# Graph kernel, first layer: four result banks for the column products, weighing and scan in halves of 16 features, index lists loaded ahead of the store

**Profiler page.** The page is one execution under the profiler, slowest core; times in us unless marked ns, Lnnn a source line. Parts: engine busy times, 40 slices in busy tenths (PEclk is TensorE's granted clock), DMA queues, the critical chain, the costliest instruction groups (busy, mean ns, idle before and its releaser), DMA issues.

```text
span 7858.3 us, 73466 instructions
## 1 busy us (share of the span) xinstructions
PE 5231.1 (67%) x24220; PEld 3679.0 (47%) x24220; DVE 5385.7 (69%) x8839; ACT 2932.1 (37%) x4377; POOL 5567.0 (71%) x5870
## 2 busy tenths in 40 slices
PE   0008899999999999967746666555565665655553
PEld 0008888888888888853322222222222222222222
DVE  8436666766666676666557777777777777777772
ACT  0004444443444444335633333433333333333431
POOL 6777777777777777745357777777777777777776
PEclk9999999999999999988866666666666666666665
DMA  4412121121112112129955555555555555555552
GB/s 107 115 46 54 48 60 48 48 59 48 47 48 59 48 47 59 47 64 383 397 181 164 165 165 165 165 164 167 166 167 165 165 165 165 165 164 165 170 167 57
DMA packets 387440, 992.41 MB, mean 126 GB/s; under 512 B 169270, under 2 KB 215395, under 8 KB 366452
## 3 DMA queue, kind: packets, MB, share of 16 engines
q0 software_dynamic: 239520, 522.99, 26.4%
q1 hardware_dynamic: 147539, 464.72, 15.8%
HBM read 590.84 MB, written 395.35 MB: 125 GB/s over the span
## 4 chain that ended last, share of the span: by engine, by line
DVE 30%; PE 24%; POOL 21%; DMA 11%; issue 10%; ACT 4%; DVEq 0%; POOLq 0%; SPq 0%; ACTq 0%
PE ps L1074 22%; POOL arena L741 20%; DVE arena L1635 9%; DMA arena<-layer_rows,edge_row_index 6%; DMA layer_rows<-arena 3%; DVE arena L1402 3%; DVE arena L1597 2%; DVE aggregate_nodes L1595 2%; DVE arena L1630 2%; DVE ps L1394 1%; DVE h_nodes L1629 1%; ACT arena L907 1%; DVE aggregate_nodes L1428 1%; POOL dst_score_at_starts L777 1%; PE ps L1162 1%
## 5 line engine op out<-in xcount | busy, mean ns | idle before, releaser
L741 POOL DMA_INDIRECT arena<-layer_rows,edge_row_index x5364 | 5083.6, 948 | 1837.2 <-issue 1664.3
L1074 PE MATMUL ps<-part_high,onehot 128*128 128x396 f32 (+1 forms) x4896 | 1800.6, 368 | 227.3 <-DVE aggregate_nodes L1428 222.7
L1074 PE MATMUL ps<-part_low,onehot 128*128 128x396 f32 (+1 forms) x4896 | 1774.8, 363 | 0.0
L1162 PE MATMUL ps<-arena,weights_and_zeros 128*128 128x384 bf16 (+1 forms) x2144 | 829.1, 387 | 1196.5 <-ACT aggregate_nodes L993 1196.5
L1074 PEld LDWEIGHTS ps<-part_high,onehot 128*128 128x128 f32 x4896 | 954.4, 195 | 294.7 <-DVE aggregate_nodes L1428 145.0
L1074 PEld LDWEIGHTS ps<-part_low,onehot 128*128 128x128 f32 x4896 | 957.3, 196 | 38.5
L1428 DVE TENSOR_TENSOR aggregate_nodes<-ps,aggregate_nodes 128x429 f32<-128x429 f32 x816 | 491.4, 602 | 666.1 <-PE ps L1074 662.2
L1635 DVE COPY_PREDICATED arena<-ps,arena 128x3072 f32<-128x3072 uint32 (+2 forms) x405 | 904.2, 2233 | 29.3 <-DVE arena L1597 1.8
L1162 PEld LDWEIGHTS ps<-arena,weights_and_zeros 128*128 128x128 bf16 x2144 | 236.9, 110 | 1439.5 <-ACT aggregate_nodes L993 1231.8
L1162 PE MATMUL ps<-h_nodes,weights_and_zeros 128*128 128x384 bf16 (+1 forms) x2144 | 824.7, 385 | 0.0
L1162 PE MATMUL ps<-weights_and_zeros 128*128 128x384 bf16 (+1 forms) x2144 | 818.4, 382 | 0.0
(11 more groups left out here) (290 smaller groups left out, 7823.2 us busy)
## 6 DMA issues: line engine op xcount, KB each, us to landing
layer_rows<-arena SPq DMA_DIRECT2D x98, 1601.5 KB, 8.2
layer_scans<-weights_and_zeros SPq DMA_DIRECT2D x134, 768.0 KB, 4.1
arena<-layer_rows,edge_row_index POOLq DMA_INDIRECT x5364, 2.9
layer_scans<-arena SPq DMA_DIRECT2D x52, 1054.0 KB, 4.2
y_in_h_at_starts<-weights_and_zeros SPq DMA_DIRECT2D x52, 1023.0 KB
weights_and_zeros<-y_in_h_at_starts SPq DMA_DIRECT2D x134, 396.0 KB, 4.0
layer_rows<-weights_and_zeros SPq DMA_DIRECT2D x49, 64.0 KB
edge_row_index<-row_of_edge SPq DMA_DIRECT2D x134, 12.0 KB
```

The source lines that it names most:

```text
L741: pool.indirect_dma_start(tile, None, table, bass.IndirectOffsetOnAxis(ap=index, axis=0)) \
L1074: ins = nc.tensor.matmul(found[col % 2][:, :, 0:wide], onehot[n % 2][:, a, c * P:(c + 1) * P], part_of_low(i, a), start=a == 0 and i == 0, ...
L1162: ins = nc.tensor.matmul(found1[e][:, 0:wide * D], onehot1[:, a, e * P:(e + 1) * P], rows, start=a == 0 and i == 0, stop=a == LOWS - 1 and ...
```

**Starting point.**

- Time, median of 3 (lowest to highest): 7868.15 us (7864.96 to 7870.71)
- The profiled execution's own time: 7860.15 us
- Its span: 7858.3 us
- Granted TensorE clock, mean: 0.816
- Busy share PE, PEld, DVE, ACT, POOL: 67%, 47%, 69%, 37%, 71%

**Computes.**

```python
src = jnp.concatenate([_s, _d, _loop]); dst = jnp.concatenate([_d, _s, _loop])
_o = jnp.argsort(dst, stable=True); src = src[_o]; dst = dst[_o]
...
def _L0_gnn_ref(h, attn_w, src, dst):
    N, d = h.shape                       # 12500, 32
    s_src = h @ attn_w[:d]
    s_dst = h @ attn_w[d:]
    e = s_src[src] + s_dst[dst]
    e = jnp.where(e >= 0, e, LEAKY_SLOPE * e)
    m = jax.ops.segment_max(e, dst, num_segments=N)
    ex = jnp.exp(e - m[dst])
    denom = jax.ops.segment_sum(ex, dst, num_segments=N)
    alpha = ex / denom[dst]
    out = jax.ops.segment_sum(h[src] * alpha[:, None], dst, num_segments=N)
    return out
...
h = jnp.maximum(_layernorm(x, axis=-1), 0.0)
x = x + _L0_gnn_ref(h, L0_gnn_attn_w, src, dst)
h = jnp.maximum(_layernorm(x, axis=-1), 0.0)
x = x + _L1_gnn_ref(h, ...)
```

**Change tried.** Four things change, all in the first layer. The result banks of `find` go from two to four (DEEP): banks 2 and 3 join 6 and 7. To make room, the product tile `b0t` shrinks from 32 to 16 features, so weighing and scan each run twice, on 16 features, in the same two banks; they now stand behind picks 0, 1, 2 and 3 of an iteration, the ready semaphores fire with the second half. The starting column of `b0t` is copied by each half instead of in `scores0`. In `store0` the load of the index list of group g + 4 stands ahead of the wait for ScalarE's copy of group g, with waits of its own: the gathers of group g landed, and the first pick of group g done.

```diff
--- before.py
+++ after.py
@@ -74,6 +74,8 @@
 BATCHES0 = COLS0 // BATCH
 HT = HIGHS + HIGHS % 2
 TAIL0 = 6
+DH = D // 2
+DEEP = 4
 EPS = 1e-5
 assert 2 * (GROUPS - NB + 1) == J and PB == 2 * R8 and CN % 2 == 0 and GROUPS1 % 2 == 0 and 0 < KT < K1
 assert J == LOWS * (HIGHS - 1) + TALL and COLS0 % BATCH == 0 and 2 * BATCH <= PC - AHEAD0 + 1 and HIGHS <= NS
@@ -343,13 +345,13 @@
         hrow = by_column[:, 0:T].bitcast(u32)
         z0p = by_column[:, 0:T]
         rest = by_column[0:D + 1, 0:WC]
-        b0t = by_column[:, 0:D * (K + 1)].rearrange("p (c k) -> p c k", k=K + 1)
-        assert D * (K + 1) <= 4 * 512
+        b0t = by_column[:, 0:DH * (K + 1)].rearrange("p (c k) -> p c k", k=K + 1)
+        assert DH * (K + 1) <= 2 * 512
         codes = ps[:, 4, 0:BATCH * P // 2].bitcast(fp16)
         neg0p, slope0 = (ps[:, 5, i * K:(i + 1) * K] for i in range(2))
         sum0 = ps[:, 5, 2 * K:3 * K + 1]
         x0b = sum0[:, 1:]
-        found = [ps[:, 6 + i, 0:HT * FP].rearrange("p (c a) -> p c a", a=HT) for i in range(2)]
+        found = [ps[:, i, 0:HT * FP].rearrange("p (c a) -> p c a", a=HT) for i in (2, 3, 6, 7)]
         zp = ps[:, 0:2, :].rearrange("p b c -> p (b c)")[:, 0:Y * (K1 + 1)].rearrange("p (c k) -> p c k", k=K1 + 1)
         msp = zp
         zp_tail = ps[:, 0:2, :].rearrange("p b c -> p (b c)")[:, 0:Y * (KT + 1)].rearrange(
@@ -621,9 +623,12 @@
             r0_c = r0_d.rearrange("(p t) c -> p t c", t=T)
 
             def store0(b, g, turn):
+                if g + NB < GROUPS:
+                    sp.wait_ge(s_g0[b], 16 * (K + KP * (turn - 1)))
+                    if turn > 1:
+                        sp.wait_ge(s_picked, (g - NB) * PC + 1)
+                    sp.dma_start(idx[:, b, :], src_c[:, bass.ds((g + NB) * K, K)]).then_inc(s_idx0[b], 16)
                 sp.wait_ge(s_r0, g + 1)
-                if g + NB < GROUPS:
-                    sp.dma_start(idx[:, b, :], src_c[:, bass.ds((g + NB) * K, K)]).then_inc(s_idx0[b], 16)
                 sp.dma_start(r0_c[:, bass.ds(g * K, K), :], r0).then_inc(s_r0_d[b], 16)
                 sp.wait_ge(s_r0_d[b], 16 * turn)
                 sp.sem_inc(s_r0_free, 1)
@@ -1066,12 +1071,12 @@
 
             def find(col):
                 n, c = col // BATCH, col % BATCH
-                if col >= 2:
-                    pe.wait_ge(s_picked, col - 1)
+                if col >= DEEP:
+                    pe.wait_ge(s_picked, col - DEEP + 1)
                 for a in range(LOWS):
                     wide = HT if a < TALL else HIGHS - 1
                     for i in range(PARTS0):
-                        ins = nc.tensor.matmul(found[col % 2][:, :, 0:wide], onehot[n % 2][:, a, c * P:(c + 1) * P],
+                        ins = nc.tensor.matmul(found[col % DEEP][:, :, 0:wide], onehot[n % 2][:, a, c * P:(c + 1) * P],
                                                part_of_low(i, a), start=a == 0 and i == 0,
                                                stop=a == LOWS - 1 and i == PARTS0 - 1)
                 ins.then_inc(s_found, 1)
@@ -1377,7 +1382,6 @@
                 u, b, at = g % NB, g % 2, bass.ds(g * K, K)
                 done(v.tensor_scalar(neg0p, cont[:, at], BIG, -BIG, ALU.mult, ALU.add))
                 v.tensor_copy(neg0, neg0p)
-                v.tensor_copy(b0t[:, :, 0], r0t[:, 0:D, K])
                 v.tensor_copy(sum0[:, 0:1], r0t[:, D, K:K + 1])
                 v.wait_ge(s_g0[u], landed0(g))
                 done(v.tensor_tensor(e0, g0[u][:, :, S0], sdst_e[:, at], ALU.add))
@@ -1389,19 +1393,35 @@
                 done(v.tensor_tensor(tm0, m0[:, b, 0:K], neg0, ALU.add))
                 v.tensor_tensor(d0[:, 0:K], tm0, m0[:, b, 1:K + 1], ALU.subtract).then_inc(s_d0, 1)
 
-            def weigh0(g):
+            def weigh0(g, half):
+                at = slice(half * DH, (half + 1) * DH)
+                rows = g0[g % NB][:, :, H0 + half * DH:H0 + (half + 1) * DH]
+                v.tensor_copy(b0t[:, :, 0], r0t[:, at, K])
                 v.wait_ge(s_x0, g + 1)
-                v.tensor_tensor(by_edge(b0t), g0[g % NB][:, :, H0:H0 + D], spread(x0b, [P, K, D]), ALU.mult) \
-                    .then_inc(s_g0_free, 1)
-                v.wait_ge(s_g0_free, g + 3)
-
-            def scan0(g):
-                if g > 0:
-                    v.wait_ge(s_r0, g)
-                v.tensor_tensor_scan(r0t[:, D, :], x0x[:, D, :], sum0, 0.0, ALU.mult, ALU.add)
-                v.tensor_tensor_scan(flat(r0t[:, 0:D, :]), flat(x0x[:, 0:D, :]), flat(b0t), 0.0, ALU.mult, ALU.add) \
-                    .then_inc(s_scan0, 1)
-                v.wait_ge(s_scan0, g + 1)
+                ins = v.tensor_tensor(by_edge(b0t), rows, spread(x0b, [P, K, DH]), ALU.mult)
+                if half == 0:
+                    done(ins)
+                else:
+                    ins.then_inc(s_g0_free, 1)
+                    v.wait_ge(s_g0_free, g + 3)
+
+            def scan0(g, half):
+                at = slice(half * DH, (half + 1) * DH)
+                if half == 0:
+                    if g > 0:
+                        v.wait_ge(s_r0, g)
+                    v.tensor_tensor_scan(r0t[:, D, :], x0x[:, D, :], sum0, 0.0, ALU.mult, ALU.add)
+                ins = v.tensor_tensor_scan(flat(r0t[:, at, :]), flat(x0x[:, at, :]), flat(b0t), 0.0, ALU.mult, ALU.add)
+                if half == 0:
+                    done(ins)
+                else:
+                    ins.then_inc(s_scan0, 1)
+                    v.wait_ge(s_scan0, g + 1)
+
+            def sums0(g):
+                for half in range(2):
+                    weigh0(g, half)
+                    scan0(g, half)
 
             def take_codes(g):
                 v.wait_ge(s_idx0[g % NB], 16 * (g // NB))
@@ -1425,7 +1445,7 @@
             def pick(g, i):
                 col = (g - NB) * PC + i
                 v.wait_ge(s_found, col + 1)
-                v.tensor_tensor(picked[col % 2], found[col % 2][:, :, 0:HIGHS],
+                v.tensor_tensor(picked[col % 2], found[col % DEEP][:, :, 0:HIGHS],
                                 high0[g % 2][:, i, :].unsqueeze(1).to_broadcast([P, FP, HIGHS]),
                                 ALU.mult).then_inc(s_picked, 1)
                 v.wait_ge(s_picked, col + 1)
@@ -1433,8 +1453,7 @@
                                      AX.X, ALU.add))
 
             scores0(0)
-            weigh0(0)
-            scan0(0)
+            sums0(0)
 
             v.wait_ge(s_tab, 16)
             tab_low = tab[:, 0:LOWS * (HIGHS - 1), 0:FP].rearrange("p (b a) c -> p a c b", a=LOWS)
@@ -1469,13 +1488,12 @@
                     if c < 2 and n + 1 < BATCHES0:
                         mark(n + 1, range(c * per, (c + 1) * per))
                     pick(to, i)
-                    if i == 0:
-                        weigh0(g)
-                    if i == 1:
-                        scan0(g)
+                    if i in (0, 2):
+                        weigh0(g, i // 2)
+                    if i in (1, 3):
+                        scan0(g, i // 2)
                 if not more:
-                    weigh0(g)
-                    scan0(g)
+                    sums0(g)
 
             F, C = D + 1, P - 1
             v.tensor_copy(cin[:, 0, :], r0t[:, :, K])
```

**Forecast.** GpSimd's gathers were to bound the first layer's loop: 608 + 48 x 56.25 = 3308 us, plus 10 for starts and some 15 for the last group, saving 160 to 172 us; predicted 7705 us, range 7680 to 7770.

**After the run.** Run time went down by 2.3%.

The kernel takes 7685.62 us (median of four, 7682.3 to 7687.27) against 7866.56 us before in the same comparison: a ratio of 0.9771, with a 95% interval of 0.9754 to 0.9787, so 181 us less. The profiled spans differ by 174.4 us (7858.3 against 7683.9).

What follows compares the result with a forecast made beforehand.

Steps and rivals of the forecast that it cites:

- The end of the loop: First layer's main loop: GpSimd's gathers become the bound, 56.25 us a group; scans end near 3333 to 3345 us, before 3505.8.
- The term for starts: GpSimd's gather loop: some 10 us for starts on top of 3308 us, so the last landing at 3318 us.
- TensorE's pace: First layer's main loop: a group of 17 column products takes TensorE 54 to 56 us, against 59.6 us before.
- What brings TensorE there: First layer's main loop: four result banks let TensorE run about 12 us through VectorE's scores, weighing and scan.
- The index list: First layer's loop: the list, for which GpSimd waits 123.5 us, is there ahead of its use.
- way to the other side: First layer's loop: delayed marks hold TensorE as before, extra operations add 1 us a group: 7885 us; chance of slower 0.03.
- VectorE's work a group: First layer's main loop: VectorE keeps time, with some 38 us a group including the extra starts of the halves.
- the 7.2 us that a group took beyond full flow: TensorE's group before, 59.6 against 52.4 us: waits for picks, codes and marks, and the lower granted clock behind them.

**Why the prediction was right in time and wrong about the banks.**

**The end of the loop: right, one term too large.** The forecast said that GpSimd would become the bound with the change: 45 gathers a group at 1.25 us, 48 groups from about 608 us, some 10 us for starts, the last rows at 3318 us, and 15 us from there to the end of the last copy, so 3333 to 3345 us. The last rows landed at 3314.3 us, and the copy ended at 3329.5 us, 15.1 us later and 3.5 us ahead of that span. That GpSimd is the bound was shown by giving TensorE one column in 17 less and GpSimd one in 45 more: 59.7 us slower for 48 gathers more, 1.24 us each. The term for starts was mis-sized: behind the 3308 us that 2160 gathers of 1.25 us from 608 us give, the last rows landed 6.3 us later and not 10. The saving in the loop was 176 us where 160 to 172 us were forecast, and the predicted time of 7705 us was 19 us above the measured 7685.62 us.

**TensorE's pace: right in size.** 54 to 56 us a group were expected, from 59.6 us; it was 54.0 us. For the time it counts only that this is under GpSimd's 56.25 us.

**What brings TensorE there: wrong.** The forecast gave this to the four result banks, which were to let TensorE run through VectorE's block of scores, weighing and scan. With two banks and the rest of the change the kernel took 7686.77 us, the same time. Nor is it the cutting into halves: with two banks, whole weighing and whole 4.34 us scan, but put behind the second and fourth pick of the group instead of the first and second, and the index list loaded early, it took 7685.78 us. With the early list and the old places it took 7788.51 us, so with the list early the new places are worth 103 us. The list is worth 157 us with the new places and two banks: with halves and the list behind ScalarE's copy the kernel took 7844.03 us. So the main cause of the gain is two things together: the list ahead of the copy, and VectorE's block of scores, weighing and scan spread over four picks instead of two. Together they bring TensorE from 59.6 us a group under the 56.25 us of GpSimd's gathers (54.9 us with halves, 54.4 us with whole operations, both with two banks), and the gathers set the end. The halves spread the block as a side effect, since their second parts stand behind the third and fourth pick.

**Why the spread is enough with two banks.** TensorE makes a column in about 3.02 us and a pick takes VectorE about 1.2 us. In the old places scores (2.3 us), weighing (2.24 us) and scan (4.34 us) stand within two picks, and with the early list TensorE waited 174.4 us for picks, up to 3.8 us at once. With one pick more ahead of the weighing and one more ahead of the scan it was 70.8 us in all and 2.7 us at most. In the group that was read closely VectorE had caught up with TensorE ahead of the weighing, where it waited 1.22 us for a product; the pause behind the scan was then 1.54 us. Which of the two added picks does more was not measured apart.

**The index list: right in direction, its weight not said.** The forecast only had the list arrive ahead of its use. With the list alone moved ahead the kernel gained 80 us, and TensorE's waits for picks fell from 213.4 us to 174.4 us. With the list left behind ScalarE's copy and the rest of the change in place it gained 114 us, 69 us short of all; TensorE then waited 110.4 us for codes made from the list. The spread delays the copy, and with it a list that waits for the copy: halves alone, with two banks and the old order of the list, gained only 23 us, and VectorE's waits for lists grew from 130 us to 207 us. So 80 us and 23 us alone become 181 us together. That the early list does this by taking away the price of the spread is read from these waits, which are gone with it; whole operations in the new places with the list left late were not run.

**Where the banks do count.** With the list left late, four banks took 7754.99 us and two 7844.03 us, so there they are worth 89 us. With the early list they spare TensorE 42 us (its last products start at 3195.3 us instead of 3237.4 us), all of it ahead of GpSimd's end.

**The marks and VectorE's load.** The forecast's way to the other side was that late marks hold TensorE at each batch as before and that the halves add 1 us a group, for 7885 us; over 48 groups 1 us makes 48 us, so by its own term it would have been 7916 us. TensorE did wait for marks, 42.0 us in 18 pauses against 4.6 us in one before, which is under 1 us a group. VectorE's work a group was forecast at 38 us, but 1836 us in 2700 us at 59.6 us a group are 40.5 us before the change; after it they are some 41 us (1981.7 us / 48). Nothing hung on this, as both lie well under 54 us.

**The granted clock.** The forecast named the lower clock behind waits as part of the 7.2 us that a group took beyond full flow. In the kernel with the early list alone TensorE ran 5 us at a mean of 0.66 behind a pause of 2.66 us, and then 12 us at 1.00, the former a mixture of the two levels of 1.2 and 2.4 GHz; one column took 4.80 us there instead of 3.02 us. The change took away most of this: the mean from 600 to 3000 us rose from 0.97 to 0.99, and with two banks, whose waits for picks are 1.7 us at most, it was 1.00. The Trainium skill, in "TensorE: Matmul & The Clock Gate", "Part 1: The HAM clock gate", says that the throttled state is the default and that activity lifts it. The trace agrees, with 0.66 in the 5 us behind the pause of 2.66 us and 1.00 in the 12 us of products that followed.

**What to carry to other kernels.**

Before giving a producer more buffers, look whether the consumer's long operations can stand further apart: with the index list early, moving two operations by one and two picks did here what two more PSUM banks and halved operations did, at no cost in space. And before speeding up the engine that looks like the bound, work out the pace of the next one from a window in which it never waited; here 1.25 us a gather in the first 600 us of the loop gave the end of the new loop within 7 us (3308 us for the gathers, 3314.3 us for their last rows). A reload that waits for the last stage of a group, though its own buffer is long free, belongs ahead of that wait, the more so if the stage is to be moved later.

**What the runs showed of the hardware.**

- The gathers' pitch was the same in both kernels where GpSimd waited for nothing: 480 in 600 us with 51 GB/s moved on the core in the kernel before and with 55 GB/s in the changed kernel, 0.94 us busy and 0.30 us between two. The rows land a median of 2.9 us after issue, so the 0.94 us are not the transfer. The Trainium skill, in "Perfetto Trace Analysis", section "DMA Instruction — SWDGE (GPSIMD)", says that the profile's interval ends when the last of GpSimd's cores has written the descriptors, and not at the end of the transfer. The trace agrees in that the last gather's interval ends 0.94 us after its start and its rows land at 2.48 us.
- Less waiting in all did not go with a higher clock. Every kernel has one pause of some 4.5 us at the start of the loop; beside it TensorE waited 83.4 us, in 107 pauses of at most 1.7 us, in the kernel with two banks, halves and the early list, and its mean granted clock from 600 to 3000 us was 1.00. In the changed kernel it waited 48.6 us, in 29 pauses of up to 3.4 us, and the clock was 0.99. One of these, for marks, lasted 2.55 us, and this is what came behind it (windows of TensorE, and the product that ends the pause):

```profile
1973.50:1978.50 5.00, 4.95 (x21) 0.66 0.18 39
1978.50:1990.00 11.50, 11.50 (x64) 1.00 0.63 196
...
1973.55 0.75 PE L1079 MATMUL ps<-part_high,onehot 128*128 128x462 f32 x1 [2.55 <-ACT onehot L892]
```

So a pause of 2.55 us was followed by the lower clock, and the pauses of up to 1.7 us were not. The kernels differ in more than the length of their pauses, so it is not shown apart that their length is the reason.
